# Second transforms one up chunk later, a ring of eight split chunks, and the finish of a tile spread over five chunks

## What was changed

The blocks of the second transform move one chunk later (`u - 5` for `u - 4`, one step more at the end). The ring of split chunks grows from six places to eight; the scratch tile `ddump` moves to make room. The nine pieces of tiles 0 to 3 ran two to a chunk from chunk 34 to 47 and then one to a chunk to 55; now each tile has five chunks, from 35 to 54, with 2, 1, 2, 1 and 3 pieces. The transposes start at chunks 41, 46, 52, 56 for 40, 44, 49, 57. Everything else stays: the signs, the sums of the down weights, and the matrix product of the weight sum, which TensorE does in step 49 in bank 7 (one of the two banks of the transposes) and VectorE reads in step 50.

```diff
-        ddump = at(200704, D, BF16)
+        ddump = at(40960, D, BF16)
...
-        HL = 6
+        HL = 8
...
         def blocks_at(u):
-            v = u - 4
+            v = u - 5
             if v < 0 or v % 4 >= 2 or v >= NCK:
                 return []
...
-        NSTEP = NCK + 2
+        NSTEP = NCK + 3
...
         def pieces_at(u):
-            if u < 34 or u >= 56:
+            if u < 35 or u >= 55:
                 return []
-            i = 2 * (u - 34) if u < 48 else u - 20
-            return [divmod(i + j, 9) for j in range(2 if u < 48 else 1)]
+            t, i = divmod(u - 35, 5)
+            return [(t, k) for k in ((0, 1), (2,), (3, 4), (5,), (6, 7, 8))[i]]
 
         def flips_at(u):
-            start = (40, 44, 49, 57)
+            start = (41, 46, 52, 56)
             return [(t, 2 * (u - start[t]) + k) for t in range(4)
                     for k in range(2) if u - start[t] in (0, 1)]
```

## The computation

```python
def fwht(x):                         # Walsh-Hadamard transform, last axis, / sqrt(n)
    ...
def act_quant(x, bits):              # per token, by the absolute maximum
    qb = float(2 ** (bits - 1) - 1)
    scale = qb / jnp.clip(jnp.max(jnp.abs(x), axis=-1, keepdims=True), EPS, None)
    q = jnp.clip(jnp.round(x * scale), -qb, qb) / scale
    ...
def weight_quant(w):                 # one scale for the whole matrix
    scale = jnp.clip(jnp.mean(jnp.abs(w)), EPS, None)
    q = jnp.clip(jnp.round(w / scale), -1.0, 1.0) * scale
    ...
def hbitlinear(x, w, bits):
    return jnp.einsum('bsd,fd->bsf', act_quant(fwht(x), bits), weight_quant(w))

x = _layernorm(x + attention(x, ...))               # strided pattern, 16 heads
h = hbitlinear(x, w_up, 8)                          # 2048 -> 4096
h = jnp.square(jax.nn.relu(h))
x = _layernorm(x + hbitlinear(h, w_down, 8))        # 4096 -> 2048
```

## Baseline

| what | before |
|---|---|
| median of 3 runs (range) | 1245.18 us (1245.01 to 1246.34) |
| the profiled execution's own time | 1250.18 us |
| its span, slowest core (all cores) | 1248.6 us (1225.4 to 1248.6) |
| TensorE busy | 1088.4 us (87%) |
| VectorE busy | 680.5 us (55%) |
| ScalarE busy | 569.0 us (46%) |
| DMA rate over the span | 244 GB/s |
| chain that ended last | TensorE 44%, DMA 25%, VectorE 14% |

### Profiler output for the unedited kernel

How to read it: one execution, slowest core, us unless ns; L and a number is a source line. 1 busy time by engine, 2 the same in 40 slices (tenths; PEclk the granted TensorE clock), 3 DMA queues, 4 the chain that set the end, 5 groups by cost and what they waited for, 6 DMA issues and landing times.

```text
span 1248.6 us, 16398 instructions; the slowest of 8 cores (1225.4 to 1248.6 us)
## 1 busy us (share of the span) xinstructions
PE 1088.4 (87%) x5700; PEld 632.2 (51%) x5743; DVE 680.5 (55%) x911; ACT 569.0 (46%) x731; POOL 106.7 (9%) x195
## 2 busy tenths in 40 slices
PE   4678989999898997898299999989798899989995
PEld 1224988999888632334144444444343344543442
DVE  2334333666630331588544455598665699936454
ACT  0001432335420331699788876568536511257531
POOL 1010010011110001011011111000001100001000
PEclk9898878889899998999599999999998999998998
DMA  9999999678999999586399998664125651177124
GB/s 289 330 341 335 338 338 304 196 252 265 305 324 335 343 334 351 163 295 229 127 328 335 333 342 282 254 247 186 34 80 217 228 204 47 43 268 263 34 102 169
DMA packets 46722, 305.60 MB, mean 245 GB/s; under 512 B 5448, under 2 KB 5704, under 8 KB 19912
## 3 DMA queue, kind: packets, MB, share of 16 engines
q0 software_dynamic: 27504, 191.38, 45.2%
q1 hardware_dynamic: 19138, 113.17, 26.4%
HBM read 287.43 MB, written 17.63 MB: 244 GB/s over the span
## 4 chain that ended last, share of the span: by engine, by line
PE 44%; DMA 25%; DVE 14%; issue 8%; ACT 4%; SPq 2%; another core or an unknown queue 1%; DVEq 0%; ACTq 0%; POOL 0%; POOLq 0%
PE pb L979 13%; DMA mem<-wdn 10%; PE pb L932 6%; PE pb L948 5%; DMA mem<-wk_t 4%; DMA mem<-wq 4%; PE pb L791 3%; PE pb L698 3%; PE pb L811 3%; DMA mem<-wo 3%; DMA mem<-xr 3%; PE pb L744 2%; SPq L469 2%; PE pb L678 2%; PE pb L632 2%
## 5 line engine op out<-in xcount | busy, mean ns | idle before, releaser
L979 PE MATMUL pb<-mem 128*128 128x512 fp8e4 x1024 | 224.5, 382 | 6.9 <-ACT mem L1638 4.3
L932 PE MATMUL pb<-mem 128*128 128x512 bf16 x1001 | 227.0, 382 | 1.4 <-issue 0.2
L1015 DVE TENSOR_REDUCE mem<-mem 128x1 f32<-128x1792 f32 x64 | 128.6, 2016 | 150.6 <-DMA mem<-xr 150.6
L979 PEld LDWEIGHTS pb<-mem 128*128 128x128 bf16 x1024 | 100.3, 98 | 129.2 <-issue 10.9
L932 PEld LDWEIGHTS pb<-mem 128*128 128x128 fp8e4 x1024 | 100.7, 99 | 120.8 <-issue 3.7
L1638 ACT ACTIVATE mem<-mem 128x2048 fp8e4<-128x2048 f32 x64 | 126.6, 1992 | 64.7 <-DVE mem L1207 57.4
L1618 ACT ACTIVATE mem<-mem 128x2048 f32<-128x2048 f32 (+1 forms) x64 | 121.7, 1903 | 38.8 <-DMA mem<-wdn 23.3
L948 PE MATMUL pb<-mem 128*128 128x512 bf16 x501 | 119.6, 389 | 20.3 <-DVE mem L1337 16.9
L632 PE MATMUL pb<-mem 128*104 128x512 f32 x128 | 69.0, 690 | 41.3 <-DMA mem<-wq 41.3
L1335 DVE CAST mem<-mem 128x512 bf16<-128x512 f32 x64 | 28.0, 437 | 126.8 <-ACT mem L1743 120.5
L948 PEld LDWEIGHTS pb<-mem 128*128 128x128 bf16 x512 | 50.0, 100 | 86.8 <-issue 32.6
(11 more groups left out here) (159 smaller groups left out, 1255.9 us busy)
## 6 DMA issues: line engine op xcount, KB each, us to landing
mem<-wdn POOLq DMA_DIRECT2D x61, 1024.0 KB, 7.1
mem<-wup POOLq DMA_DIRECT2D x57, 1024.0 KB, 16.7
mem<-xr POOLq DMA_DIRECT2D x64, 896.0 KB, 12.6
mem<-wq SPq DMA_DIRECT2D x16, 1024.0 KB, 42.1
mem<-wk_t SPq DMA_DIRECT2D x16, 1024.0 KB, 27.3
mem<-wv SPq DMA_DIRECT2D x16, 1024.0 KB, 18.4
mem<-wo SPq DMA_DIRECT2D x16, 1024.0 KB, 25.5
mem<-xw_t SPq DMA_DIRECT2D x13, 640.0 KB, 9.1
```

Of the source, the lines that this page charges most:

```text
L932: mm = te.matmul(pb[b][:, :], upr[m % 3][:, c0:c0 + 128], xq[h][:, cc * 512:(cc + 1) * 512], start=(cc == 0), stop=(cc == NCH - 1))
L979: mm = te.matmul(pb[b][:, :], hq[t][:, fc * 128:(fc + 1) * 128], dn[q % 2][fc // 16][:, c0:c0 + 512], start=(fc == 0), stop=(fc == NFCH - 1))
L1015: v_x.up(ve.tensor_reduce(xpart[:, j:j + 1], slots[k][:, 0:XRW], AXL.X, AX.add), ("x", j))
```

## Forecast, written ahead of the run

TensorE, almost without a gap, was taken to set the end, losing only waits for VectorE and ScalarE. 7.2 + 6 + 1.6 - 5 = 10 us less, partly lost on other cores, gave 1236.5 us, range 1229 to 1246.

## Measured

The edit hardly moved the run time (-0.48%).

| what | before | after |
|---|---|---|
| median (range) | 1245.1 us (1242.27 to 1246.34) | 1239.74 us (1235.66 to 1240.76) |
| ratio, 95% interval | | 0.9952 (0.9934 to 0.9969) |
| the profiled execution's own time | 1250.18 us | 1235.66 us |
| its span, slowest core (all cores) | 1248.6 us (1225.4 to 1248.6) | 1234.1 us (1220.6 to 1234.1) |
| TensorE, VectorE, ScalarE busy | 1088.4, 680.5, 569.0 us | 1082.1, 680.8, 568.1 us |

The kernel became 5.4 us faster. Some executions of any of these kernels are slowed by a lower clock on one die; ratios and their intervals leave those out. The two profiled executions lie at opposite ends of their kernels' times, so the 14.5 us between their spans say too much; the stage itself must be measured.

What follows compares the result with a forecast made beforehand.

Steps and rivals of the forecast that it cites:

- The weight sum's bank: Steps 49 and 50: with the transposes moved off them, waits of 5.3 and 1.9 us go, 7.2 us together.
- slow matmuls: TensorE after a long wait: 31 matmuls took 8.6 us for 7.0 at full speed; some 1.6 us come back.
- The short block waits: Second transform's blocks waiting for a split: 6.2 us of short waits, covered by one more chunk; about 6 us go.
- The early sum: Gains claimed before the charge: 7.2 us of bank 7 waits, 6 of short block waits, 1.6 of slow matmuls.
- The late waits: Steps with signs: two block waits for a split, 6.0 and 3.0 us, left nearly whole.
- The charge: Late steps: 5 us lost to two more pieces, 4.6 us, before a split, and to pieces crowding their chunk.
- Partly lost on cores that wait elsewhere: Whole kernel: part of the 10 us gain was to be lost on cores that wait elsewhere; no separate size.
- The way to the other side: Round trips with three pieces in chunk 54 delay the down projection beyond the saving: 1250 us; slower given 0.11.

## Review

### Why the prediction was right, and its one wrong size

**The main cause.** 8.6 us were predicted (1236.5 us) and 5.4 measured (1239.74). The stage of the change, from VectorE's split of chunk 28 (the cut of a chunk into its two bf16 parts) to the first matmul of the down projection, became 6.7 us shorter (214.9 to 208.2 us, medians over the cores). This is a balance. Up to the split of chunk 52 15.3 us were won, because TensorE hardly waits there for VectorE or ScalarE any more. Behind it 8.3 us were lost: the pieces that moved into chunks 52 to 54 lengthen a round trip of ScalarE and VectorE (chunks 52 to 55 took 29.9 us for 23.6), and the later blocks wait for banks that VectorE has not yet read.

**The weight sum's bank: right.** Before, the transposes of tile 2 and the product of the weight sum used bank 7 in the same steps. The prediction had the 7.2 us of waits around it go, and 1.6 us of slow matmuls behind them. With the change both waits are gone; 0.7 us of others stand in their places. With this alone, tile 2's transposes at chunk 51 for 49 and all else as before, one wait went and the other fell from 5.3 to 1.8 us; the stage fell by 8.1 us, and the ratio of times was 0.9940 (0.9904 to 0.9977).

**The short block waits: right, but the parts don't add.** About 6 us of short waits of the blocks for a split were said to go, since the blocks come one chunk later. Between chunks 28 and 52 none is left. But only 4.3 of those 6.2 us lay there, the rest ahead of chunk 28. The early sum, 7.2 + 6 + 1.6 = 14.8 us, therefore meets the 14.8 us won on the core of the profiles (15.3 by the medians) partly by luck: what is missing from the short waits is made up by about 1.8 us of transposes that only moved behind chunk 52. The parts overlap, too. Between chunks 32 and 52 the later blocks and the ring alone gave 10.8 us and pieces and transposes alone 10.9, but both together 15.7: they remove partly the same lag. From 770 to 891 us of the changed kernel TensorE was busy 120.7 of 121 us at a granted clock of 1.00, so no waits are left there to remove.

**The late waits: the mechanism right, the size short.** Two late waits of the blocks for a split (6.0 and 3.0 us) the prediction left nearly whole. It charged 5 us, because two more pieces of 2.3 us now come before the split that the longest wait is for. This is the mis-sized term: 8.3 us were lost for 5. VectorE after the change shows it, around chunk 52 to 53 (start us, us, instruction):

```profile
893.72 0.42 DVE L1335 CAST mem<-mem 128x512 bf16<-128x512 f32 x1
...
895.05 2.36 DVE L1381 TENSOR_TENSOR mem<-mem 128x1024 f32<-128x1024 f32 x2
897.51 2.29 DVE L1385 TENSOR_REDUCE mem<-mem 128x1 f32<-128x2048 f32 x1
899.72 1.28 DVE L1207 TENSOR_SCALAR mem<-mem 128x2048 f32<-128x2048 f32 x1
904.47 0.43 DVE L1335 CAST mem<-mem 128x512 bf16<-128x512 f32 x1 [3.47 <-ACT mem L1743]
```

and ScalarE in the same stretch:

```profile
892.54 1.92 ACT L1754 ACTIVATE mem<-pb 128x1024 bf16<-128x1024 f16 x2
901.09 2.00 ACT L1638 ACTIVATE mem<-mem 128x2048 fp8e4<-128x2048 f32 x1 [6.63 <-DVE mem L1207]
903.00 0.58 ACT L1740 ACTIVATE mem<-pb 128x512 f32<-128x512 f32 x1
903.67 0.63 ACT L1743 ACTIVATE mem<-mem 128x512 f32<-128x512 f32 x1
904.21 1.92 ACT L1754 ACTIVATE mem<-pb 128x1024 bf16<-128x1024 f16 x2
909.38 2.00 ACT L1638 ACTIVATE mem<-mem 128x2048 fp8e4<-128x2048 f32 x1 [3.25 <-DVE mem L1207]
```

Read it as one chain: the split of chunk 52 (893.72), the pieces (4.7 us, L1381 and L1385), then the round of a down weight (L1207), the sign that waited 6.63 us for it (L1638, 2.00 us), and only behind the sign the relu and the square of chunk 53 (L1740, L1743), for which VectorE sat idle 3.47 us before that chunk's split (904.47). The chunk took 10.8 us (893.72 to 904.47). What VectorE does between split and round is a link of this chain, so it lengthens the chunk. The copies of transposes that moved into these steps (L1754) do not: ScalarE still waits 6.63 and 3.25 us for a round after them. Before, steps 52 to 54 held a maximum, the small scale operations and one 1.3 us pass; now a butterfly step and a maximum stand in 52, a maximum in 53, and the scale operations with both last passes in 54, which is 4.7 + 1.3 = 6.0 us more. Splits 52 to 55 went from 23.6 to 29.9 us, 6.3 more, and with pieces and transposes alone, blocks as before, to 29.9 too. The charge left out the last pass, which had stood behind the split of chunk 55, and it left out the banks: with the later blocks TensorE waits no longer for the split but for VectorE to read a bank (9.1 us of late waits became 13.0), and with the later blocks alone the first down matmul already came 3.3 us later against the split of chunk 63, at 23.6 us for chunks 52 to 55.

That this chain and not TensorE or the sum of VectorE's work sets the pace of the changed kernel there was shown by cutting it: with each sign behind the next chunk's relu, the same instructions took 66.7 us from split 52 to 63 for 82.2, and the stage 192.6 for 208.2 (two timed executions, at 0.982 and 0.988 of the kernel before). In chunks 52 to 55 only 5.2 us could be won so, as VectorE is then busy almost without a gap. The bank waits fell from three late ones, 13.0 us, to two, 4.5 us, with the banks unchanged. So the wait for the banks is mostly where the slow chain shows on TensorE, not its cause. Not wholly: with two more banks for the last blocks alone, the stage ended 6.9 us earlier, with part of it given back afterwards; the timed ratio of that run, 0.9899 (0.9828 to 0.9971), is too wide to say how much remains. How the two shares of the late loss split to the tenth stays open.

**"Partly lost on cores that wait elsewhere": not seen.** The stage became shorter on all eight cores, by 5.9 to 8.0 us.

**The way to the other side** was the same chain, growing until the down projection starts later. It grew, and with the banks 8.3 us were lost, which was not enough to take back 15.3.

### What to carry to other kernels

When two engines hand a small item back and forth in program order, price the loop as a sum, not by the busier engine. Here 6.0 us of passes put between its links cost 6.3 us, and one reordering that takes a link out of the loop (the sign behind the next relu) took 15.6 us off the stage, more than two further banks did (6.9). A wait that changes its name after an edit (split to bank) has not been removed; look for the chain that both names end in. Before moving whole stages, look for a single shared buffer with two users in one step: one start number was worth as much as this change.

### What the runs showed of the hardware

What a pause of TensorE costs includes what it does to its clock. Two stretches of the changed kernel and, below, two of the kernel before; the second line of the first pair and the first line of the second pair start at the end of a late wait of about 6 us (window, length in us, busy us of TensorE, its weight loads, VectorE, ScalarE and GpSimd with instructions, granted clock, share and GB/s of DMA):

```profile
885.00:905.00 20.00, 19.98 (x117) 9.82 (x115) 15.14 (x18) 8.10 (x10) 0.53 (x1) 1.00 0.19 57
911.00:923.00 12.00, 12.00 (x50) 5.04 (x50) 9.76 (x19) 4.19 (x6) 0.77 (x2) 0.76 0.38 131
```

```profile
943.00:950.00 7.00, 7.00 (x23) 2.76 (x22) 3.42 (x5) 3.12 (x3) 1.23 (x2) 0.65 0.93 321
950.00:971.00 21.00, 17.85 (x106) 8.95 (x107) 13.28 (x19) 15.00 (x14) 2.32 (x4) 1.00 0.57 213
```

The granted clock is 1.00 ahead of the wait in the first kernel and again 7 us behind it in the second, and 0.76 and 0.65 right behind the waits: part of these ran at the lower of its two levels, 1.2 GHz for 2.4. After the change 8 matmuls took 3.57 us behind the 5.94 us wait where 8 took 1.89 ahead of it. The Trainium skill ("TensorE: Matmul & The Clock Gate", Part 1) states these two levels, and the trace agrees: 8 matmuls of the same shape took 1.9 times as long.

A shorter pause can do the same, but need not. With the later blocks and the ring alone, TensorE waited 1.9 us for a copy and then did one small product. On the slowest core the next 16 up matmuls took 5.30 us for 3.62, at a granted clock of 0.66; on six of the eight cores, after the same wait, they ran at full speed (3.61 us for 15 or 16).
